# Routed experts with a packed unit table, a ring of input tiles, and the PSUM copy on another engine

**Profiler page.** One profiled execution on the slowest core, in us unless ns is written; L12 is line 12 of the kernel. 1 busy time (PEld: TensorE's weight loads), 2 busy tenths in 40 slices (PEclk: granted clock), 3 DMA queues, 4 the chain that ended last, 5 costly groups with the idle time before them and its releaser, 6 DMA issues.

```text
span 433.6 us, 8234 instructions
## 1 busy us (share of the span) xinstructions
PE 311.9 (72%) x2102; PEld 262.9 (61%) x2102; DVE 237.9 (55%) x1025; ACT 204.7 (47%) x606; POOL 224.7 (52%) x249
## 2 busy tenths in 40 slices
PE   7397797799649622027888888888887888888882
PEld 5175776587436511015777777777777777777771
DVE  4226869888886876962444445444444444433331
ACT  3254567667554300006565555555556556444440
POOL 5601400386678577767730377777777333233331
PEclk9859678978986665556999999999999999999997
DMA  8923003513111111111210012111211000001000
GB/s 215 311 64 97 1 0 99 136 51 89 34 47 42 39 46 53 53 47 53 61 34 2 21 52 60 53 58 55 59 53 56 25 20 26 26 19 33 22 25 18
DMA packets 26705, 24.42 MB, mean 56 GB/s; under 512 B 3987, under 2 KB 23587, under 8 KB 26662
## 3 DMA queue, kind: packets, MB, share of 16 engines
q0 software_dynamic: 6144, 13.32, 9.9%
q1 hardware_dynamic: 20518, 10.58, 9.1%
HBM read 15.14 MB, written 8.75 MB: 55 GB/s over the span
## 4 chain that ended last, share of the span: by engine, by line
PE 38%; issue 19%; POOL 18%; DVE 16%; DVEq 3%; ACT 2%; DMA 2%; POOLq 0%; ACTq 0%
PE at_ps L1240 17%; POOL sorted_rows L340 11%; PE wh_ps L1220 7%; DVE rows L1036 6%; PE at_ps L1238 4%; POOL rstd L349 4%; PE wh_ps L1107 3%; DVEq L1036 2%; DVE rows L610 2%; PE q_ps L1212 1%; DVEq L1017 1%; DVE bn L630 1%; DVE bn L638 1%; ACT wh L421 1%; POOL rows L370 1%
## 5 line engine op out<-in xcount | busy, mean ns | idle before, releaser
L527 ACT ACTIVATE hid<-wh_ps,unit_w 128x128 f32<-128x128 f32 x310 | 97.0, 364 | 103.3 <-PE wh_ps L1220 103.3
L1036 DVE SCALAR_TENSOR_TENSOR rows<-at_ps,rows 128x128 f32 x155 | 54.4, 351 | 126.1 <-PE at_ps L1240 125.4
L376 POOL DMA_INDIRECT out_x<-rows x64 | 62.6, 978 | 91.9 <-DVE rows L1036 82.5
L1240 PE MATMUL at_ps<-experts,hid 128*128 x620 | 105.7, 293 | 0.0
L1220 PE MATMUL wh_ps<-xnT,unit_w 128*128 x620 | 96.3, 279 | 0.5 <-DVE xnT L1029 0.5
L1240 PEld LDWEIGHTS at_ps<-experts,hid 128*128 128x128 f32 x620 | 81.2, 191 | 4.3
L1220 PEld LDWEIGHTS wh_ps<-xnT,unit_w 128*128 128x128 f32 x620 | 82.7, 194 | 1.1 <-issue 0.8
L340 POOL DMA_INDIRECT sorted_rows<-rows,pos x64 | 64.5, 1009 | 33.5 <-issue 17.3
L370 POOL DMA_INDIRECT rows<-sorted_rows,row_of x64 | 61.4, 959 | 20.8 <-issue 17.4
L1238 PE MATMUL at_ps<-experts,ones_bf 65*128 x155 | 35.0, 226 | 39.6 <-DVE rows L1036 37.9
L1238 PEld LDWEIGHTS at_ps<-experts,ones_bf 65*128 65x128 bf16 x155 | 15.2, 98 | 54.1 <-issue 54.1
(11 more groups left out here) (188 smaller groups left out, 407.6 us busy)
## 6 DMA issues: line engine op xcount, KB each, us to landing
xnT<-in_x SPq DMA_DIRECT2D x8, 512.0 KB, 4.6
adj_sb<-in_adj SPq DMA_DIRECT2D x8, 512.0 KB, 5.2
experts<-in_L_ffn_W SPq DMA_DIRECT2D x1, 1024.0 KB, 6.7
experts<-in_L_ffn_W SPq DMA_DIRECT2D x2, 512.0 KB, 8.0
sorted_rows<-rows,pos POOLq DMA_INDIRECT x64, 2.4
rows<-sorted_rows,row_of POOLq DMA_INDIRECT x64, 2.5
out_x<-rows POOLq DMA_INDIRECT x64, 2.2
w_raw<-in_L_gnn_W SPq DMA_DIRECT2D x1, 64.0 KB, 3.2
```

What stands on the lines that cost most here:

```text
L376: nc.gpsimd.indirect_dma_start(out=out_v, out_offset=bass.IndirectOffsetOnAxis(ap=rows[:, q + 1, TOK:TOK + 1].bitcast(I32), axis=0), in_=r ...
L527: last = nc.scalar.activation(hid[:, n % HR, c, :], wh_ps[:, n % 3, c * P:(c + 1) * P], ACT.Gelu, bias=unit_w[:, n % WR, B1 + c:B1 + c + 1])
L1036: nc.vector.scalar_tensor_tensor(out=o, in0=at_ps[:, n % 3, 0:P], scalar=rows_flat[:, bass.ds(cw + CW, 1)], in1=o, op0=ALU.mult, op1=ALU.a ...
L1240: last = nc.tensor.matmul(at_ps[:, n % 3, 0:P], hid[:, n % HR, c, :], experts[:, bass.ds(e, 1), W2C + c * P:W2C + (c + 1) * P], start=Fals ...
```

**Starting point.**

| | before |
|---|---|
| median time | 433.7 us |
| the profiled execution's own time | 435.39 us |
| its span | 433.6 us |
| mean granted TensorE clock | 0.871 |
| TensorE matmuls busy | 311.9 us, 72% |
| VectorE busy | 237.9 us, 55% |
| ScalarE busy | 204.7 us, 47% |
| GpSimd busy | 224.7 us, 52% |
| chain that ended last | PE 38%, issue 19%, POOL 18%, DVE 16%, DVEq 3% |

**Task.**

```python
# x: (64, 128, 128) f32, 8192 rows of 128; adj: (64, 128, 128)
def gnn(h, adj, W, a):                       # one attention layer per graph
    Wh = h @ W
    e = leaky_relu((Wh @ a1)[:, :, None] + (Wh @ a2)[:, None, :], 0.2)
    return softmax(where(adj > 0, e, -9e15), axis=2) @ Wh

def ffn(x, gate_w, gate_b, W1, b1, W2, b2):  # E = 8 experts, D = 128, H = 256
    probs = softmax(x @ gate_w + gate_b)
    cw = top-2 of probs scattered into zeros(N, E)
    out = 0
    for e in range(8):
        out += cw[:, e:e+1] * (gelu(x @ W1[e] + b1[e]) @ W2[e] + b2[e])
    return out

x = x + gnn(layernorm(x), adj, W, a)
x = x + ffn(layernorm(x), ...)
```

**Change tried.** VectorE copies each unit's transposed tile from `xnT` into a ring of six tiles, `unit_x`, from which `up` reads at a fixed address. The table's three rows become one word for a pair of units, with two experts and two tiles in it; engines load one word a pair and take the numbers out of it by shifts and masks in registers. ScalarE now does `copy_xnT`. The weights ring has eight places in the place of six, and its copies run six units ahead.

```diff
-AHEAD = 5
+AHEAD = 6
+WORDS = UP // 2
-WR = 6
+WR = 8
+XA = 4
+XS = 6
+TF = 128
+FIELD = TF * E
+        def expert_in(word, k):
+            return within(word >> 17 if k == 0 else word & (E - 1), E - 1)
+
+        def tile_in(word, k):
+            return within((word >> (10 if k == 0 else 3)) & (TF - 1), NT)
@@ scalar
+            def copy_xnT(q):
+                act.wait_ge(xnT_done, q + 1)
+                nc.scalar.activation(xnT[:, q + 1, :], q_ps[:, (q % 2) * 512:(q % 2) * 512 + P], ACT.Copy)\
+                    .then_inc(xnT_ready, 1)
             for n in range(NU):
                 gelu(n)
-                if n % 2 == 0 and n // 2 + 5 < NT:
-                    normalise(n // 2 + 5)
+                if n % 2 == 0:
+                    if n // 2 + 3 < NT:
+                        copy_xnT(n // 2 + 3)
+                    if n // 2 + 5 < NT:
+                        normalise(n // 2 + 5)
@@ vector
-            def numbers_of(n):
-                count = min(2, NU - n)
-                got = load_numbers(table[0:1, :, n + AHEAD:n + AHEAD + count])
-                return [got[k * count:(k + 1) * count] for k in range(3)]
-            def copy_xnT(q):
-                dve.wait_ge(xnT_done, q + 1)
-                nc.vector.tensor_copy(xnT[:, q + 1, :], q_ps[:, (q % 2) * 512:(q % 2) * 512 + P]).then_inc(xnT_ready, 1)
+            def copy_x(n, word):
+                tile = tile_in(word, n % 2)
+                dve.wait_ge(xnT_ready, min(n // 2 + 1, NT))
+                nc.vector.tensor_copy(unit_x[:, n % XS, :], xnT[:, bass.ds(tile, 1), :]).then_inc(unit_ready, 1)
-            def combine(n, tile, cw):
+            def combine(n, word):
+                tile = tile_in(word, n % 2)
+                e = expert_in(word, n % 2)
                 dve.wait_ge(down_done, n + 1)
                 if n >= 1:
                     dve.wait_ge(o_added, n)
-                nc.vector.scalar_tensor_tensor(out=o, in0=at_ps[:, n % 3, 0:P], scalar=rows_flat[:, bass.ds(cw + CW, 1)], in1=o,
-                                               op0=ALU.mult, op1=ALU.add).then_inc(o_added, 1)
+                nc.vector.scalar_tensor_tensor(out=o, in0=at_ps[:, n % 3, 0:P], scalar=rows_flat[:, bass.ds(tile * ROW + e + CW, 1)],
+                                               in1=o, op0=ALU.mult, op1=ALU.add).then_inc(o_added, 1)
+            for j in range((NU + 1) // 2):
+                n = 2 * j
+                if n + AHEAD < NU:
+                    copy_weights(n + AHEAD, expert_in(words[j + AHEAD // 2], 0))
+                if n + XA < NU:
+                    copy_x(n + XA, words[j + XA // 2])
+                combine(n, words[j])
+                if n + 1 + AHEAD < NU:
+                    copy_weights(n + 1 + AHEAD, expert_in(words[j + AHEAD // 2], 1))
+                if n + 2 + AHEAD < NU:
+                    words.append(load_word(j + 1 + AHEAD // 2))
+                if n + 1 + XA < NU:
+                    copy_x(n + 1 + XA, words[j + XA // 2])
+                if n + 1 < NU:
+                    combine(n + 1, words[j])
@@ tensor
-            def up(n, tile):
-                pe.wait_ge(weights_ready, n + 1)
-                pe.wait_ge(xnT_ready, min(n // 2 + 1, NT))
+            def up(n):
+                pe.wait_ge(unit_ready, unit_copies(n))
                 if n >= 3:
                     pe.wait_ge(hid_ready, n - 2)
                 for c in range(HC):
                     last = nc.tensor.matmul(wh_ps[:, n % 3, c * P:(c + 1) * P], unit_w[:, n % WR, c * P:(c + 1) * P],
-                                            xnT[:, bass.ds(tile, 1), :], start=True, stop=True)
+                                            unit_x[:, n % XS, :], start=True, stop=True)
-            for n in range(0, NU, 2):
-                experts_of, tiles_of = following
-                if n // 2 + 3 < NT:
-                    turn(n // 2 + 3)
+            for j in range((NU + 1) // 2):
+                n = 2 * j
+                if j + 3 < NT:
+                    turn(j + 3)
                 if n + 2 < NU:
-                    up(n + 2, tiles_of[0])
-                down(n, experts_of[0])
+                    up(n + 2)
+                down(n, words[j])
+                if n + 3 < NU:
+                    up(n + 3)
+                if n + 4 < NU:
+                    words.append(load_word(j + 2))
                 if n + 1 < NU:
-                    if n + 3 < NU:
-                        up(n + 3, tiles_of[1])
-                    next_experts = load_numbers(table[0:1, 0, n + 2:n + 4])
-                    next_tiles = load_numbers(table[0:1, 1, AHEAD + n + 4:AHEAD + n + 6])
-                    following = next_experts, next_tiles
-                    down(n + 1, experts_of[1])
+                    down(n + 1, words[j])
```

More of the change, by code:

```diff
@@ L37 @@
 ABSENT = -1000.0
+XA = 4
+XS = 6
+TF = 128
+FIELD = TF * E
+WORD_MAX = ((E - 1) * TF + NT) * FIELD + NT * E + E - 1
 HALF_MASK = -(2.0 ** 52)
@@ L41 @@
 WB = 3
-BOUNDED = "the table holds numbers of experts (0 to 7), of tiles (0 to 64) and offsets made of both"
+BOUNDED = "a word of the table holds two tiles (0 to 64) and two experts (0 to 7), a field each"
 EPS = 1e-5
@@ L87, in build @@
         unit_no = sb("unit_no", [P, UP])
-        value_cols = sb("value_cols", [P, E + 1], BF16)
+        value_cols = sb("value_cols", [P, 2, E + 1], BF16)
         part_i = sb("part_i", [P, 1], I32)
@@ L107, in build @@
         unit_w = sb("unit_w", [P, WR, W2C])
+        unit_x = sb("unit_x", [P, XS, P])
         xnT = sb("xnT", [P, NT + 1, P])
@@ L166, in build @@
         units = sb("units", [P, E, UP], BF16)
-        table = sb("table", [1, 3, UP + AHEAD], I32)
+        odd_units = sb("odd_units", [1, WORDS])
+        table = sb("table", [1, WORDS], I32)
         xn = sb("xn", [P, XN, P])
@@ L226, in build @@
         xnT_ready = sem("xnT_ready")
-        weights_ready = sem("weights_ready")
+        unit_ready = sem("unit_ready")
         up_done = sem("up_done")
@@ L537, in normalise @@
                                      scale=t[:, RSTD:RSTD + 1]).then_inc(xn_ready, 1)
+            def copy_xnT(q):
+                act.wait_ge(xnT_done, q + 1)
+                nc.scalar.activation(xnT[:, q + 1, :], q_ps[:, (q % 2) * 512:(q % 2) * 512 + P], ACT.Copy)\
+                    .then_inc(xnT_ready, 1)
             for q in range(5):
                 normalise(q)
+                if q >= 2:
+                    copy_xnT(q - 2)
             for n in range(NU):
                 gelu(n)
-                if n % 2 == 0 and n // 2 + 5 < NT:
-                    normalise(n // 2 + 5)
+                if n % 2 == 0:
[3 more added lines that the diff above has]
+                        normalise(n // 2 + 5)
         @block.vector
@@ L932, in _ @@
             nc.vector.tensor_scalar(expert_no[:, :], place[:, :], -1.0, float(E), ALU.mult, ALU.add)
-            nc.vector.tensor_scalar(value_cols[:, E:E + 1], part[:, :], 1.0, None, ALU.add)
+            nc.vector.tensor_scalar(value_cols[:, 0, E:E + 1], part[:, :], 1.0, None, ALU.add)
+            nc.vector.tensor_scalar(value_cols[:, 1, E:E + 1], part[:, :], float(E), float(E), ALU.mult, ALU.add)
             nc.vector.tensor_scalar(bounds[:, 0:1], part[:, :], float(P), None, ALU.mult)
@@ L936, in _ @@
             table_wait(1)
-            nc.vector.tensor_copy(value_cols[:, 0:E], expert_no[:, :])
+            nc.vector.tensor_scalar(value_cols[:, 0, 0:E], expert_no[:, :], float(TF), None, ALU.mult)
+            nc.vector.tensor_copy(value_cols[:, 1, 0:E], expert_no[:, :])
             nc.vector.tensor_tensor(lower[:, :, :], expert_no[:, None, :].broadcast_to([P, E, E]),
@@ L1002, in _ @@
             dve.wait_ge(table_done, 1)
-            nc.vector.tensor_copy(table[0:1, 0, 0:UP], wh_ps[0:1, 0, 0:UP])
-            nc.vector.tensor_copy(table[0:1, 1, AHEAD:AHEAD + UP], wh_ps[0:1, 1, 0:UP]).then_inc(table_step, 1)
+            nc.vector.tensor_copy(odd_units[0:1, :], wh_ps[0:1, 1, 0:WORDS]).then_inc(table_step, 1)
             table_wait(31)
-            nc.vector.scalar_tensor_tensor(out=table[0:1, 2, AHEAD:AHEAD + UP], in0=table[0:1, 1, AHEAD:AHEAD + UP],
-                                           scalar=float(ROW), in1=table[0:1, 0, 0:UP], op0=ALU.mult, op1=ALU.add)\
-                .then_inc(table_ready, 1)
+            nc.vector.scalar_tensor_tensor(out=table[0:1, :], in0=wh_ps[0:1, 0, 0:WORDS], scalar=float(FIELD),
+                                           in1=odd_units[0:1, :], op0=ALU.mult, op1=ALU.add).then_inc(table_ready, 1)
@@ L1010, in _ @@
             rows_flat = rows[:, :, :].rearrange("n t w -> n (t w)")
-            last_cw = NT * ROW + E - 1
             def copy_weights(n, e):
[L1014 to L1020, removed]
@@ L1022, in numbers_of @@
-            def numbers_of(n):
-                count = min(2, NU - n)
-                got = load_numbers(table[0:1, :, n + AHEAD:n + AHEAD + count])
-                return [got[k * count:(k + 1) * count] for k in range(3)]
```

(88 more changed lines are left out.)

**Forecast.** The prediction took TensorE to bound the second stage. Removing all its idle time, 40 us on 77.5 pairs, would give 394 us; 8 us left for unpacking and uncovered waits made 402 us, range 390 to 421.

**After the run.** Run time went down by 9.2%.

| | before | after |
|---|---|---|
| median time | 433.7 us | 394.85 us (392.99 to 395.70, 4 runs) |
| the profiled execution's own time | 435.39 us | 394.76 us |
| its span | 433.6 us | 393.0 us |
| first and last matmul of `up` start at | 198.6 and 422.7 us | 196.9 and 382.0 us |
| mean granted TensorE clock | 0.871 | 0.849 |

The ratio of the times is 0.9085, 95% interval 0.9028 to 0.9142: 39 us faster. From the first to the last `up` the second stage took 224.1 us and takes 185.1 us, 39.0 us less, so the gain is in that stage; its first `up` also starts 1.7 us earlier in this profile. The granted clock in it is 1.00 from 210 us on (the full 2.4 GHz) as before. The lower mean comes mostly from a shorter second stage beside a first stage that ran at 0.75 in both; from 200 to 210 us it was 0.69 after and 0.89 before.

What follows compares the result with a forecast made beforehand.

Steps and rivals of the forecast that it cites:

- The place of the bound: Second stage: TensorE is the bound, idle 0.52 us a pair ahead of `down`'s bias matmul, for register loads, not VectorE's combine.
- The price of a load: TensorE's four table loads a pair: about 0.2 us each; four cannot hide under the 0.6 us of `up`, one can.
- The fixed address: In `up` on TensorE: the change leaves a fixed address there beside one load a pair; no size of its own given.
- The unpacking: Shift or mask added to `down` on TensorE: 0.1 us a pair, 8 us, shared with waits that a shorter pair uncovers.
- The ceiling: Second stage: all of TensorE's idle time on 77.5 pairs is 40 us, which would give 394 us.
- the allowance: Added to the 394 us: 0.1 us a pair, 8 us, for unpacking and for waits that a shorter pair uncovers.
- ScalarE's load: ScalarE's gelu, normalisation and new copy in the second stage: 2.1 us, fitting a pair of 2.4 us with little slack.
- The way to the other side: VectorE's unpacking takes over 0.5 us a unit, not overlapping its copies; VectorE bounds at 3.0 us a pair, about 441 us.

**Why the prediction was right, and where it was not.**

**The main cause of the 39 us is the work of TensorE's sequencer between the matmuls.** Before, it loaded four table values into registers for each pair of units, 1.09 us, and made a register address ahead of each first layer; after, it loads one packed value, 0.30 us, and the first layer reads at a fixed address. The sequencer set the pace before: over the pairs from 240 to 350 us, its records (loads, register instructions, semaphore waits) with every wait taken out add up to 2.80 us of the 2.94 us of a pair. In the kernel after they add up to at most 1.99 of 2.42 us. With the two loads of two values put back on TensorE alone the kernel took 426.5 us, 31.6 us more than the 394.85 us of the whole change. With the ring of tiles taken away, so that the first layer has its register address again, it took 412.4 us, 17.6 us more. In steps from the kernel before: the packed word without the ring and with the copy out of PSUM still on VectorE 433.9 to 411.2 us, then the ring 411.2 to 383.1 us, then the copy on ScalarE 383.1 to 394.85 us. The third part of the change thus gives back 11.7 us of the 50.8 us that the other two bring. The deeper weights ring and VectorE's shorter load came with the packed word and were not tested apart. In the kernel before, the first layer's matmuls never waited from 240 to 420 us, so the deeper ring had nothing to give there.

**The place of the bound was right.** The forecast took TensorE for the bound, and its idle time ahead of the bias matmul, 0.52 us a pair, for the price of the register loads there and not of VectorE's combine, which the profile names as the releaser. VectorE's work was left as in the whole change when TensorE's loads were put back, and most of the time came back, 31.6 of 39 us: it was the loads. The forecast did not say that the bound within TensorE was its sequencer.

**The price of a load was undersized, and its form misread.** The forecast spoke of four loads at about 0.2 us, from the 1.03 us that VectorE stood ahead of its first weight copy. They are two instructions of two values, 0.545 us each, 0.27 us a value. The direct records were in the trace of the kernel before, among those of the sequencers: VectorE's load itself took 0.85 us of the 1.03 us, and TensorE's took 1.09 us a pair. That one load would be hidden and four values not was right: with two loads of one value, 0.60 us, the kernel took 2.2 us more than the whole change, and with two of two, 1.07 us, 31.6 us more. But the second load of one value was not hidden under the matmuls of `up`, as the forecast reckoned it: in the kernel after, TensorE's sequencer waits behind the load for ScalarE's gelu, 0.48 us a pair, and with the second load 0.10 us. With the copy later in ScalarE's order a pair leaves the sequencer 0.33 us (2.19 less 1.86), so that a second load of 0.36 us would just stick out; that is an estimate from these numbers, and no run shows it.

**The fixed address was left without a term.** The forecast listed it beside the load and priced only the load. Without the ring the same single load took 17.6 us more, and 28.1 us more where ScalarE's order was not in the way. The trace says why. Unpacking a tile's number and making an address of it puts three register instructions ahead of each first layer, and they hold the sequencer 0.30 us each time, 0.60 us a pair. Its records then add up to 2.48 of 2.62 us: it is the bound again. The ring takes them away, and with the copy out of PSUM on VectorE the pair goes from 2.62 to 2.23 us. The sequencer's records then need 1.88 us of it, so it is no longer what sets the pace.

**The unpacking was small on TensorE only because of the ring.** The forecast kept 0.1 us a pair for unpacking and for other waits. In the whole change TensorE unpacks only the numbers of the experts, about 0.13 us a pair of its sequencer's time. With the packed word alone it unpacks the tiles too: there the loads took the sequencer 0.83 us a pair less, from start to start, the unpacking took 0.52 us of that back, and the pair got 0.32 us shorter, 22.7 us in all. The ring moves the unpacking of the tiles to VectorE.

**The ceiling was wrong, and the allowance was for something else.** "All the idle time on 77.5 pairs is 40 us, which would give 394 us" takes the idle time of the matmul rows for all that could be won, with 8 us kept back for unpacking. The time came to 394.85 us, but that it lies so near is chance, since it is the sum of two other numbers: the same work with the copy out of PSUM placed later in ScalarE's order takes 380.4 us, 53.5 us less than before, and ScalarE's order costs 14.4 us of it. The time lies in the forecast's range of 390 to 421 us because what its ceiling left out and what ScalarE's order costs nearly cancel. The idle time of the matmuls hides gaps, since a matmul's record overlaps the weight load behind it. The weight loads of the bias matmul show more: 54.1 us idle before, 13.2 us in the kernel after, 3.1 us with the copy later in ScalarE's order. In the kernel after, TensorE's matmuls are busy 49.5 of 50 us from 280 to 330 us, and still the other order does a pair in 2.13 us in the place of 2.40 (near 301 us in both traces). The Trainium skill, "Perfetto Trace Analysis", section "Tensor Engine Instruction (MATMUL, LD_WEIGHTS)", says that a matmul's end in the profile is estimated and not observed; this trace agrees in so far as a row that is 99% busy still held 0.27 us a pair.

**ScalarE's load was counted, its order was not.** The forecast added up its work, 2.1 us in a pair of 2.4, and found that it fits. It does: with the copy later, ScalarE is busy 43.4 of 50 us and the kernel is faster. What the sum left out is that ScalarE works in order, that the copy waits for a turn, and that the turn stands on TensorE behind the `down` that waits for ScalarE's next gelu. In the timeline of the kernel after, turn to copy is 0.31 us, copy to gelu 0.56 us, the gelu and the way to the bias matmul 0.86 us, and from there to the next turn 0.67 us: 2.40 us, which is the pair. ScalarE's idle time ahead of the copy, 39.0 us, was not slack but part of that ring.

**The way to the other side did not come.** VectorE's unpacking was feared to take over 0.5 us a unit. From 220 to 370 us VectorE stood idle 18.2 us ahead of 126 tile copies and 15.5 us ahead of 126 combines with no other engine to wait for, 0.27 us a unit in all, and even with the copy out of PSUM added to it the kernel took 383.1 us.

**What to carry to other kernels.**

Where an engine's instructions take addresses from registers, price its sequencer as a stage of its own: read the start times of its loads, register instructions and semaphore waits for one round, and add up their distances without the waits. If they come to the time of the round, the sequencer is the bound, whatever busy matmuls say. Packing several small numbers into one word saves loads and costs register arithmetic, so count both; a fixed address ahead of a matmul saves that arithmetic too. Read TensorE's headroom from the idle time of the weight loads, not from busy matmuls.

When work moves to an engine with free time, its place in that engine's order matters more than its length: do not put an instruction that waits for an engine's next result ahead of the one for which that engine waits.

**What the runs showed of the hardware.**

A load of table values from SBUF into registers took 0.30 us for one value on TensorE and on VectorE, 0.54 us for two on TensorE, and on VectorE 0.85 us for five values of one row and 1.46 us for two values of each of three rows. On TensorE's sequencer the next record starts 0.36 us after the start of a load of one value and 0.59 us after that of two, and 0.09 to 0.10 us after a register instruction of 32 to 36 ns. TensorE's sequencer runs ahead of the array, which is why such a load can be hidden: after, the load starts at 302.0 us, while the matmuls of the `up` that stands ahead of it start at 302.54. The Trainium skill, "Perfetto Trace Analysis", section "Sequencer Loop", says that the sequencer pushes an engine's instructions into a queue and executes control instructions itself, with which this trace agrees. Without the ring, where the `up` ahead of the load has three register instructions, the load starts at 302.2 us and the matmuls of that `up` at 302.19: there it was not ahead.

The releaser that the profile names for the same gap was VectorE's combine in one kernel and ScalarE's gelu in another, while in both the loads were what stood there.
